# A 4096-step recurrence: low half of the state from prepared factors, the cell's tanh kept in PSUM, one product moved behind the low ones

## The edit

Three things are changed in the step. The low part of `h` is computed from `tanh_c` and a factor `1 + tanh_o` that is prepared earlier in a [128, 1] tile, instead of from the stored fp32 `h`. `tanh_c` lies in PSUM beside the doubled cell instead of in SBUF. On TensorE the output gate's product of the low weights with the high part of `h` comes behind three of the products with the low part.

```diff
+        o_twice = ph.sb("o_twice", [P, 1])
         terms = ph.sb("terms", [P, 2])
-        c_twice = ph.ps("c_twice", [P, 1])
-        tanh_c = ph.sb("tanh_c", [P, 1])
+        cell = ph.ps("cell", [P, 2])
+        c_twice, tanh_c = cell[:, 0:1], cell[:, 1:2]
...
                 for w in range(2):
                     for g in range(3):
                         part(w, g, 0)
-                for w in range(2):
-                    part(w, 3, 0)
+                part(0, 3, 0)
                 pe.wait_ge(low_ready, n + 1)
                 part(0, 0, 1)
                 part(0, 1, 1)
                 part(0, 2, 1).then_inc(gates_ready, 1)
+                part(1, 3, 0)
                 part(0, 3, 1).then_inc(gate_o_ready, 1)
...
-                nc.scalar.activation(tanh_c[:, :], c_twice[:, :], ACT.Tanh, scale=0.5).then_inc(tanh_c_ready, 1)
+                nc.scalar.activation(tanh_c, c_twice, ACT.Tanh, scale=0.5).then_inc(tanh_c_ready, 1)
...
                 nc.vector.scalar_tensor_tensor(out=terms[:, :], in0=tanhs[:, 0:2], scalar=1.0, in1=tanhs[:, 2:4],
-                                               op0=ALU.add, op1=ALU.mult, accum_out=c_twice[:, :]).then_inc(c_ready, 1)
+                                               op0=ALU.add, op1=ALU.mult, accum_out=c_twice).then_inc(c_ready, 1)
+                dve.wait_ge(tanh_o_ready, n + 1)
+                nc.vector.tensor_scalar(o_twice[:, :], tanh_o[:, :], 1.0, None, ALU.add).then_inc(o_twice_ready, 1)
 
                 dve.wait_ge(tanh_c_ready, n + 1)
-                dve.wait_ge(tanh_o_ready, n + 1)
                 nc.vector.scalar_tensor_tensor(out=h_parts[:, n % NH, 0:1], in0=tanh_o[:, :], scalar=1.0,
-                                               in1=tanh_c[:, :], op0=ALU.add, op1=ALU.mult).then_inc(high_ready, 1)
+                                               in1=tanh_c, op0=ALU.add, op1=ALU.mult).then_inc(high_ready, 1)
                 nc.vector.scalar_tensor_tensor(out=T.hid_t[:, n:n + 1], in0=tanh_o[:, :], scalar=1.0,
-                                               in1=tanh_c[:, :], op0=ALU.add, op1=ALU.mult).then_inc(full_ready, 1)
-                dve.wait_ge(full_ready, n + 1)
+                                               in1=tanh_c, op0=ALU.add, op1=ALU.mult).then_inc(full_ready, 1)
                 dve.wait_ge(high_ready, n + 2)
-                nc.vector.tensor_tensor(h_parts[:, n % NH, 1:2], T.hid_t[:, n:n + 1], h_parts[:, n % NH, 0:1],
-                                        ALU.subtract).then_inc(low_ready, 1)
+                dve.wait_ge(o_twice_ready, n + 1)
+                nc.vector.scalar_tensor_tensor(out=h_parts[:, n % NH, 1:2], in0=tanh_c, scalar=o_twice[:, :],
+                                               in1=h_parts[:, n % NH, 0:1], op0=ALU.mult,
+                                               op1=ALU.subtract).then_inc(low_ready, 1)
```

More of the change, by code:

```diff
@@ L374, in lstm @@
         high_ready, low_ready, full_ready = ph.sem("high_ready"), ph.sem("low_ready"), ph.sem("full_ready")
+        o_twice_ready = ph.sem("o_twice_ready")
         ring = ph.sb("ring", [P, NRING, G])
@@ L563, in _ @@
             s.done(nc.vector.tensor_tensor(wrec[:, 1, :, :], wtmp[:, :, :], wrec[:, 0, :, :], ALU.subtract))
-            nc.vector.memset(c_twice[:, :], 0.0).then_inc(weights_ready, 1)
+            nc.vector.memset(cell[:, :], 0.0).then_inc(weights_ready, 1)
             nc.vector.memset(tanhs[:, 3:4], 0.0).then_inc(c_kept, 1)
@@ L572, in step @@
                 nc.vector.scalar_tensor_tensor(out=terms[:, :], in0=tanhs[:, 0:2], scalar=1.0, in1=tanhs[:, 2:4],
-                                               op0=ALU.add, op1=ALU.mult, accum_out=c_twice[:, :]).then_inc(c_ready, 1)
+                                               op0=ALU.add, op1=ALU.mult, accum_out=c_twice).then_inc(c_ready, 1)
+                dve.wait_ge(tanh_o_ready, n + 1)
+                nc.vector.tensor_scalar(o_twice[:, :], tanh_o[:, :], 1.0, None, ALU.add).then_inc(o_twice_ready, 1)
                 dve.wait_ge(tanh_c_ready, n + 1)
-                dve.wait_ge(tanh_o_ready, n + 1)
                 nc.vector.scalar_tensor_tensor(out=h_parts[:, n % NH, 0:1], in0=tanh_o[:, :], scalar=1.0,
-                                               in1=tanh_c[:, :], op0=ALU.add, op1=ALU.mult).then_inc(high_ready, 1)
+                                               in1=tanh_c, op0=ALU.add, op1=ALU.mult).then_inc(high_ready, 1)
                 nc.vector.scalar_tensor_tensor(out=T.hid_t[:, n:n + 1], in0=tanh_o[:, :], scalar=1.0,
-                                               in1=tanh_c[:, :], op0=ALU.add, op1=ALU.mult).then_inc(full_ready, 1)
-                dve.wait_ge(full_ready, n + 1)
+                                               in1=tanh_c, op0=ALU.add, op1=ALU.mult).then_inc(full_ready, 1)
                 dve.wait_ge(high_ready, n + 2)
-                nc.vector.tensor_tensor(h_parts[:, n % NH, 1:2], T.hid_t[:, n:n + 1], h_parts[:, n % NH, 0:1],
-                                        ALU.subtract).then_inc(low_ready, 1)
+                dve.wait_ge(o_twice_ready, n + 1)
+                nc.vector.scalar_tensor_tensor(out=h_parts[:, n % NH, 1:2], in0=tanh_c, scalar=o_twice[:, :],
+                                               in1=h_parts[:, n % NH, 0:1], op0=ALU.mult,
+                                               op1=ALU.subtract).then_inc(low_ready, 1)
                 dve.wait_ge(c_ready, n + 1)
-                nc.vector.tensor_scalar(tanhs[:, 3:4], c_twice[:, :], 0.5, None, ALU.mult).then_inc(c_kept, 1)
+                nc.vector.tensor_scalar(tanhs[:, 3:4], c_twice, 0.5, None, ALU.mult).then_inc(c_kept, 1)
             def beside(v):
```

## The program it belongs to

```python
x_proj = jnp.einsum('btd,gd->btg', x, W_ih) + b_ih + b_hh
def step(carry, xp):
    h, c = carry
    gates = xp + h @ W_hh.T
    i, f, g, o = jnp.split(gates, 4, axis=-1)
    c = jax.nn.sigmoid(f) * c + jax.nn.sigmoid(i) * jnp.tanh(g)
    h = jax.nn.sigmoid(o) * jnp.tanh(c)
    return ((h, c), h)
```

## The kernel as it stood

| | before |
|---|---|
| median of 3 runs | 8224.17 us (8221.12 to 8402.44) |
| profiled execution: its span | 8221.7 us |
| TensorE busy | 4932.7 us (60%) |
| VectorE busy | 5540.9 us (67%) |
| ScalarE busy | 3013.1 us (37%) |
| granted clock, whole span | 0.615 |
| granted clock in the step stage (3000 to 3023 us) | 0.50 |
| first and last write of the high part of `h` | 110.2 and 5995.2 us |

### One profiled run, no edit

One profiled execution on the slowest core, in us unless ns is written; L12 is line 12 of the kernel. 1 busy time (PEld: TensorE's weight loads), 2 busy tenths in 40 slices (PEclk: granted clock), 3 DMA queues, 4 the chain that ended last, 5 costly groups with the idle time before them and its releaser, 6 DMA issues. The chain is left out here.

```text
span 8221.7 us, 184444 instructions
## 1 busy us (share of the span) xinstructions
PE 4932.7 (60%) x58839; PEld 3253.2 (40%) x58912; DVE 5540.9 (67%) x30793; ACT 3013.1 (37%) x14890; POOL 312.8 (4%) x566
## 2 busy tenths in 40 slices
PE   4555555555555555555555555554368699899799
PEld 3444444444444444444444444443334222444344
DVE  7666666666666666666666666666466779777644
ACT  3333333333333333333333333333210600577333
POOL 0000000000000000000000000000000700000011
PEclk6555555555555555555555555555579879999899
DMA  1000000000000000000000000000036000000000
GB/s 43 13 13 13 13 13 13 13 13 13 13 13 13 13 13 13 12 13 13 13 13 13 13 13 13 13 13 3 2 122 207 25 0 0 2 0 0 23 4 5
DMA packets 87484, 160.01 MB, mean 19 GB/s; under 512 B 7415, under 2 KB 17567, under 8 KB 86561
## 3 DMA queue, kind: packets, MB, share of 16 engines
q1 hardware_dynamic: 86561, 148.83, 5.8%
HBM read 146.71 MB, written 2.10 MB: 18 GB/s over the span
## 5 line engine op out<-in xcount | busy, mean ns | idle before, releaser
L432 PE MATMUL lstm_gates<-lstm_h_parts,lstm_wrec 128*128 128x1 f16 x36864 | 2080.3, 170 | 2896.7 <-DVE lstm_h_parts L577 2888.5
L432 PEld LDWEIGHTS lstm_gates<-lstm_h_parts,lstm_wrec 128*128 128x128 f16 x36864 | 1630.5, 107 | 3499.2 <-DVE lstm_h_parts L577 3488.4
L488 ACT ACTIVATE lstm_tanhs<-lstm_gates 128x3 f32<-128x3 f32 x4096 | 707.4, 173 | 2771.5 <-PE lstm_gates L432 2771.3
L432 PE MATMUL lstm_gate_o<-lstm_h_parts,lstm_wrec 128*128 128x1 f16 x12288 | 1440.7, 165 | 0.0
L577 DVE SCALAR_TENSOR_TENSOR lstm_h_parts<-lstm_tanh_o,lstm_tanh_c 128x1 f16<-128x1 f32 x4096 | 664.4, 162 | 970.3 <-ACT lstm_tanh_c L494 970.3
L572 DVE SCALAR_TENSOR_TENSOR lstm_terms<-lstm_tanhs 128x2 f32<-128x2 f32 x4096 | 656.1, 160 | 773.5 <-ACT lstm_tanhs L488 549.5
L596 DVE RECIPROCAL lstm_rec<-lstm_dist 128x52 f32<-128x52 f32 (+1 forms) x2560 | 1171.7, 461 | 4.2 <-issue 4.2
L494 ACT ACTIVATE lstm_tanh_c<-lstm_c_twice 128x1 f32<-128x1 f32 x4096 | 700.9, 171 | 947.7 <-DVE lstm_terms L572 947.7
L432 PEld LDWEIGHTS lstm_gate_o<-lstm_h_parts,lstm_wrec 128*128 128x128 f16 x12288 | 961.1, 104 | 0.0
L455 PE MATMUL lstm_acc<-msg,lstm_wt 128*128 128x128 f32 x2048 | 780.9, 488 | 38.1 <-DVE lstm_wt L604 38.1
L583 DVE TENSOR_TENSOR lstm_h_parts<-hid_t,lstm_h_parts 128x1 f16<-128x1 f32 x4096 | 666.5, 163 | 165.6 <-DVE hid_t L579 12.9
(11 more groups left out here) (253 smaller groups left out, 5690.7 us busy)
## 6 DMA issues: line engine op xcount, KB each, us to landing
lstm_ring<-in_adj SPq DMA_DIRECT2D x256, 256.0 KB, 2.7
gnn_ring<-in_adj SPq DMA_DIRECT2D x64, 1024.0 KB, 5.3
w<-in_w SPq DMA_DIRECT2D x2, 1364.0 KB, 8.2
heads_cos<-in_cos SPq DMA_DIRECT2D x32, 64.0 KB, 2.1
heads_sin<-in_sin SPq DMA_DIRECT2D x32, 64.0 KB, 2.0
out<-x SPq DMA_DIRECT2D x8, 256.0 KB, 2.3
w<-in_w SPq DMA_DIRECT2D x2, 512.0 KB
heads_wqk<-in_wqk SPq DMA_DIRECT2D x1, 768.0 KB, 4.3
```

Source lines behind the costliest of these rows:

```text
L432: return nc.tensor.matmul(o, wrec[:, w, g, :], h_parts[:, (n - 1) % NH, k:k + 1], start=False, stop=True, skip_group_check=True)
L488: nc.scalar.activation(tanhs[:, 0:3], gates[t % 2][:, i, :], ACT.Tanh, scale=unscale).then_inc(tanhs_ready, 1)
```

## Timing with the edit

Run time went down by 1.7%.

| | before | after |
|---|---|---|
| median | 8223.08 us (5 runs) | 8079.92 us (5 runs) |
| after to before | | 0.9825, interval 0.9809 to 0.9841 |
| profiled execution: its time, its span | 8224.2, 8221.7 us | 8259.4, 8257.6 us |
| high part of `h`, first and last write | 110.2, 5995.2 us | 109.9, 5851.5 us |
| step, from these (4095 intervals) | 1.4371 us | 1.4021 us |

The kernel is 143 us faster (1.7%). The recurrence alone gives 5885.0 - 5741.6 = 143.4 us, the whole of the measured difference; 35 ns a step.

A forecast was written before the change was run, and what follows sets the result against it. The prediction took the recurrence's chain of waits, 1.43 us a step, as the bound, set by the last low product's issue. It took 0.04 us saved 4096 times, 164 us, giving 8060 us, range 7930 to 8200.

The forecast's parts named there:

- The stage: The recurrence: one chain of waits, 1.43 us a step, 4096 times, with the last low product's issue deciding.
- the steps behind the 164 us: Low products' start in the recurrence: 0.05 to 0.06 us saved, 0.02 with the scalar's price; 0.04 taken, 4096 times.
- the moved product: TensorE's queue ahead of the low products: seven products instead of eight, so free at 3002.16 us.
- The price of the per-partition scalar: VectorE's new low-part operation: reading one such scalar may cost about 0.03 us, leaving a saving of 0.02.
- The earlier start: Low part on VectorE: starts after the high part, at 3001.93 to 3001.95 us, and ends at 3002.09 to 3002.11.
- The strongest other way: High part on VectorE: reading tanh_c from PSUM delays it up to 0.06 us; 246 us more, 8470 us.
- The prepared factor: VectorE's wait for the cell's tanh: the factor fits into those 0.24 us, so nothing was charged.

## Review

### Why the time came out near the forecast, and for other reasons

The forecast was 8060 us, 164 us less; measured are 8080, 143 less, inside the range. The stage was right: the recurrence is a chain of waits, and its step fell from 1.4371 to 1.4021 us, which accounts for the whole 143 us. But the forecast put all of the 164 us down to the low part and the moved product, which gave 39 to 64. Of the steps behind the 164 us three missed, and their errors nearly cancelled: that the two numbers lie close is luck.

**The main cause is the cell's tanh in PSUM, for which the forecast had put down nothing, neither cost nor gain.** With the tanh alone put back into SBUF the changed kernel took 8184.1 us, 104 more. From the other side, with the tanh in PSUM and the low part computed the old way, the kernel took 8144.0 us, 80 less than before. So 80 to 104 of the 143 us go with this place. The chain shows it: ScalarE's operation took 171 ns with its output in SBUF and 156 with its output in PSUM, and it is waited for in every step; 15 ns, 4096 times, are 62 us. The rest stands at the end of this section. The forecast had looked only at the reader of the new place. No run gave the tanh a PSUM tile apart from the doubled cell's, so PSUM as such and the shared tile aren't told apart.

The Trainium skill says in "ScalarE: Activation LUTs", section "Step-by-step: what each stage is for", that PSUM is the lower-latency destination for ScalarE. The trace agrees, and the amount here is 15 ns.

**The price of the per-partition scalar was mis-sized.** The forecast took about 0.03 us, half of the 55 ns between a 128x128 pass with two such scalars (346 ns) and one with none (291), and then 0.04 us as the saving, between the 0.02 with that price and the 0.05 to 0.06 without. With the constant 1.0 in its place, which leaves the factor out of the low part, the operation took 161 ns instead of 222: one scalar costs 61 ns. The halving went wrong because the two passes are different operations, the first with one tensor operand and the second with two. The trace of the kernel before also has the second's kind, with other arithmetic and one such scalar (minimum, median, maximum ns), and there one alone comes with the 55 ns:

```profile
L166 DVE SCALAR_TENSOR_TENSOR h<-xn,rms_inv,ln_w x64: 342/346/352, 6381.5 to 7677.8; 128x128 f32<-128x128 f32 x64
```

The earlier start, 0.08 us, is therefore mostly eaten, and the low part ends 0.41 us after the start of the high part instead of 0.43. Its share is 39 us (the changed kernel with the tanh in SBUF against the kernel before) to 64 us (the low part put back to the old way, in the changed kernel). The two shares add up along either path: 80 + 64 or 39 + 104 us.

**The moved product was counted as part of the saving, and is worth nothing here.** The forecast let TensorE be free at the same moment as the low part's arrival because one product less stood ahead. With the product put back in its old place the kernel took 8075.5 and 8081.7 us against 8079.9, and the step was 1.4021 us in both traces. TensorE waits for the low part in either order. Only with the low part some 60 ns earlier does the move count: with the constant scalar the kernel took 7838.2 us, and 7912.7 with the product put back as well, 75 us.

**The strongest other way did not come.** The forecast's fear was that reading the cell's tanh from PSUM holds the high part back by up to 0.06 us. The high part's operation took 157 ns with that operand in PSUM, 162 before. The prepared factor, too, stayed where the forecast put it: in one step of the trace it runs from 3000.77 to 3000.97 us, and that step's high part starts at 3001.13, 0.03 us after the cell's tanh.

In "VectorE: DVE Perf Modes", section "The TRN2 errata — SBUF-src ops pay a fixed extra latency per instruction", the Trainium skill gives VectorE a fixed 120 cycles for a PSUM source and 58 for an SBUF source, at 0.96 GHz: an estimate of 65 ns more for the read, 264 us over 4096 steps and a slower kernel. Here the measurement decides: the operation with one of its two operands in PSUM was not longer but 5 ns shorter.

The place of the tanh is worth 104 us, 25 ns a step, with the new low part, and 80 us, 19 ns, with the old one. Averaged over all steps of the traces, the tanh's own operation gives 15 ns in both cases. The low part's end comes 6 ns sooner after the start of the high part with the new low part and 3 with the old, and the first and the third low product start 4 ns closer together with the new and 1 with the old. Why the products draw closer together stays open.

### What to carry to other kernels

In a chain of short waits, ask of every operand's place what it does to the writer as well as to the reader; here the tanh's place in PSUM gave more (80 to 104 us) than the rewritten arithmetic (39 to 64). Giving an operation a per-partition scalar so that it can start earlier cost 61 ns here, on an operation of 161, so price the new form before counting the earlier start. And take work from ahead of a wait only where the queue, not the arrival, ends that wait: the same move was worth nothing in one kernel and 75 us in another. Where two waits stand ahead of one instruction, look which of them ends last, and time both orders: here the order was worth 313 us.

### What the runs showed of the hardware that was not expected

The order in which two waits are written ahead of one VectorE instruction cost 313 us. With the wait for the output gate's tanh (long over) first and that for the cell's tanh (the late one) second, the instruction started 0.10 us after the late tanh ended; with the late one first and the other second, 0.03 us. The two kernels, 8456.8 and 8144.0 us, differ in nothing else. Where a single wait stands ahead of the instruction, as in the changed kernel, it is 0.03 us as well. In these traces the wait written second is an instruction of its own, of 21 ns; when it is the late one, it starts 36 ns after the tanh has ended, and the operation 48 ns after it. Why the operation follows only after these 48 ns is not shown.

VectorE's 128x1 operation with one per-partition scalar took 222 ns, with a constant 161, both with the same two tensor operands. ScalarE's 128x1 tanh of the cell took 171 ns into SBUF and 156 into PSUM.
